# Row maxima in another bank, a product spread wider, its gate on other engines

## What was changed

Row maxima of all groups but the first are transposed at step 6 (was 12) into pV, the bank of the v2 product, under their own semaphores. The v2 product runs in the even steps 8 to 30. ScalarE copies it to SBUF in step 1 of the next group, GpSimd multiplies it by the gate, whose load is issued later. VectorE takes the row maximum at step 0 (was 4). Before the loop, VectorE reads the maxima of a group step ahead of the wait for that step's product, and squares one group later.

```diff
-AT_M, AT_OUT, AT_GATE = 12, 10, 26
+AT_M, AT_OUT, AT_V = 6, 10, 8
 def v2_at(j):
-    if j % 2 == 1 or not 2 <= j <= 22:
+    k, n = (j - AT_V) // 2, (32 - AT_V) // 2
+    if j % 2 == 1 or k < 0:
         return range(0)
-    first = 3 * (j // 2 - 1)
-    return range(first, min(first + 3, 32))
+    return range(32 * k // n, 32 * (k + 1) // n)
 def slot_jobs():
...
-            if j == AT_M and m + 1 < NG:
-                jobs.append(("M", m + 1))
 sync_prog:
             def spread_m(G):
-                e.wait_ge(s_Jc, job_no["M", G] + 1)
+                e.wait_ge(*((s_Jc, job_no["M", 0] + 1) if G == 0 else (s_mc, G)))
...
+            def load_rt(m):
+                (p, sq), Q, i = kq(m // 4), chunk_of(m), m % 2
                 if m >= 2:
-                    e.wait_ge(s_gv, m - 1)
+                    e.wait_ge(s_gm, m - 1)
                 e.wait_ge(s_ro, 16 * (Q + 1))
                 e.dma_start(rtq[i][:, :], r_sc[Q][:, p * 512:(p + 1) * 512]).then_inc(s_rt[i], 16)
...
+                if m + 1 < NG:
+                    load_rt(m + 1)
                 if m >= 1:
                     store_out(m - 1)
 gpsimd_prog, add_part(m):
+                e.wait_ge(s_gv, m + 1)
+                e.wait_ge(s_rt[i], 16 * (m // 2 + 1))
+                e.wait_ge(s_sc, 2 * m + 2)
+                e.tensor_tensor(gv[i][:, :], gv[i][:, :], rtq[i][:, :], ALU.mult).then_inc(s_gm, 1)
+                e.wait_ge(s_gm, m + 1)
                 e.wait_ge(s_xp[i], 16 * (m // 2 + 1))
-                e.wait_ge(s_gv, m + 1)
-                e.wait_ge(s_sc, 2 * m + 2)
                 e.tensor_tensor(xp[i][:, :], xp[i][:, :], gv[i][:, :], ALU.add).then_inc(s_gx, 1)
 tensor_prog, maxima(G), G > 0:
+                if G >= 2:
+                    e.wait_ge(s_gv, G - 1)
                 e.wait_ge(s_m8, G + 1)
-                e.transpose(pX[sl].ap().bitcast(BF)[0:8, 0:128], m8[G % 2][:, :], id_bf[:, :]).then_inc(s_J, 1)
+                e.transpose(pV.ap().bitcast(BF)[0:8, 0:128], m8[G % 2][:, :], id_bf[:, :]).then_inc(s_Mt, 1)
 product_v2(m_, 0):
                         e.wait_ge(s_gv, m_)
+                    if m_ + 1 < NG:
+                        e.wait_ge(s_mc, m_ + 1)
 scalar_prog:
+            def copy_v2(m_):
+                i = m_ % 2
+                e.wait_ge(s_V, m_ + 1)
+                if m_ >= 2:
+                    e.wait_ge(s_gx, m_ - 1)
+                e.activation(gv[i][:, :], pV[:, :], AF.Copy).then_inc(s_gv, 1)
...
+                if j == 1 and m_ >= 1:
+                    copy_v2(m_ - 1)
                 e.wait_ge(s_S, n + 1)
 vector_prog:
+            def square(Q, i):
+                e.wait_ge(s_rl, 8 * Q + i + 1)
...
             def copy_m(G):
...
-                e.tensor_copy(mrow[G % 2][:, :], pX[n % 2].ap().bitcast(BF)[0:8, 0:128]).then_inc(s_Jc, 1)
+                e.tensor_copy(mrow[G % 2][:, :], pV.ap().bitcast(BF)[0:8, 0:128]).then_inc(s_mc, 1)
-            def gate(m_):
...
-                e.tensor_tensor(gv[i][:, :], pV[:, :], rtq[i][:, :], ALU.mult).then_inc(s_gv, 1)
...
+                if g >= FIRST_A:
+                    prologue(2 * (g - FIRST_A))
+                    prologue(2 * (g - FIRST_A) + 1)
+                    kind, Q, i = group_at(g - 1)
+                    if kind == "k2" and Q == 7:
+                        square(Q, i)
+                    continue
                 kind, Q, i = group_at(g)
-                if g > FIRST_A:
-                    prologue(2 * (g - FIRST_A - 1))
-                    prologue(2 * (g - FIRST_A - 1) + 1)
                 e.wait_ge(s_g, g + 1)
...
-                    if j == 4 and m_ + 1 < NG:
+                    if j == 0 and m_ + 1 < NG:
                         row_max(m_ + 1)
...
-                    if j == AT_GATE:
-                        gate(m_)
```

More of the change, by code:

```diff
@@ L285, in build_program @@
         s_gv = sem("s_gv")
+        s_gm = sem("s_gm")
         s_gx = sem("s_gx")
+        s_Mt = sem("s_Mt")
+        s_mc = sem("s_mc")
         s_E = sem("s_E")
@@ L374, in load_v2 @@
             def load_v2(m):
-                (p, sq), Q, i = kq(m // 4), chunk_of(m), m % 2
+                Q, i = chunk_of(m), m % 2
                 if m >= 2:
@@ L454, in sync_prog @@
                     load_v2(0)
+                    load_rt(0)
             spread_m(0)
@@ L581, in round_m @@
                 if G >= 2:
-                    e.wait_ge(s_J, job_no["M", G - 2] + 1)
+                    e.wait_ge(*((s_J, job_no["M", 0] + 1) if G == 2 else (s_Mt, G - 2)))
                     e.wait_ge(s_eps, G - 1)
@@ L751, in maxima @@
             def maxima(G):
-                sl = slot_free(("M", G))
+                if G == 0:
+                    sl = slot_free(("M", 0))
+                    e.wait_ge(s_m8, 1)
+                    e.transpose(pX[sl].ap().bitcast(BF)[0:8, 0:128], m8[0][:, :], id_bf[:, :]).then_inc(s_J, 1)
+                    return
+                if G >= 2:
+                    e.wait_ge(s_gv, G - 1)
                 e.wait_ge(s_m8, G + 1)
-                e.transpose(pX[sl].ap().bitcast(BF)[0:8, 0:128], m8[G % 2][:, :], id_bf[:, :]).then_inc(s_J, 1)
+                e.transpose(pV.ap().bitcast(BF)[0:8, 0:128], m8[G % 2][:, :], id_bf[:, :]).then_inc(s_Mt, 1)
             def scores(n):
@@ L959, in scalar_prog @@
                     copy_o(n - LAG)
+            copy_v2(NG - 1)
             copy_o(32 * NG - 1)
@@ L1047, in search_b @@
                 dep(e.tensor_tensor(cur, cur, kc[:, :], ALU.max))
+            def square(Q, i):
+                e.wait_ge(s_rl, 8 * Q + i + 1)
+                if Q > 0 and i % 4 == 0:
+                    e.wait_ge(s_kao[i // 4], 16 * Q)
+                e.tensor_tensor(kact[:, i * QT:(i + 1) * QT], rl[i % 2][:, :], rl[i % 2][:, :],
+                                ALU.mult).then_inc(s_ka, 1)
             def block_max(G, i):
@@ L1069, in copy_m @@
             def copy_m(G):
-                n = job_no["M", G]
-                e.wait_ge(s_J, n + 1)
+                if G == 0:
+                    n = job_no["M", 0]
+                    e.wait_ge(s_J, n + 1)
+                    e.tensor_copy(mrow[0][:, :], pX[n % 2].ap().bitcast(BF)[0:8, 0:128]).then_inc(s_Jc, 1)
+                    return
+                e.wait_ge(s_Mt, G)
                 if G >= 2:
                     e.wait_ge(s_mw, 16 * (G - 1))
-                e.tensor_copy(mrow[G % 2][:, :], pX[n % 2].ap().bitcast(BF)[0:8, 0:128]).then_inc(s_Jc, 1)
+                e.tensor_copy(mrow[G % 2][:, :], pV.ap().bitcast(BF)[0:8, 0:128]).then_inc(s_mc, 1)
             def recip(m_):
@@ L1176, in vector_prog @@
                 elif kind == "k2":
[L1177 to L1183, removed]
+                    square(Q, i)
+            prologue(32)
             for m_ in range(NG):
```

## The computation

```python
xn = layernorm(x)
x = x + attn(xn, Wq, bq, Wk, bk, Wv, bv) + ffn(xn, W_r, W_k, W_v, mu_r, mu_k)

def attn(...):     # 16 heads of 64; blocks of 32 rows; the 1024 best block pairs are taken exactly
    low = Qmean @ Kmean.T * SCALE
    hi_mask = (low - row_max + band) >= threshold         # threshold by top_k
    hi = Q_block @ K_block.T * SCALE                      # for the chosen pairs
    max_vals = max of hi over a row                       # "row maxima"
    num = exp(hi - max) @ V  + exp(low ... ) @ Vmean      # both with corrections
    den = the sums of the same exponentials + 1e-6
    return num / den

def ffn(...):
    r = sigmoid(xr @ W_r.T)
    k_act = square(relu(xk @ W_k.T))
    return r * (k_act @ W_v.T)                            # "v2 product" and "gate"
```

## Where the time went without the edit

| what | value |
|---|---|
| time, median of 3 runs | 2256.58 us (2253.16 to 2392.68) |
| the profiled execution: its time, and its span on the slowest core | 2238.41 us, 2236.6 us |
| PE matmul busy | 2052.5 us (92%) |
| DVE (VectorE) busy | 1669.6 us (75%) |
| ACT (ScalarE) busy | 1505.1 us (67%) |
| POOL (GpSimd) busy | 576.1 us (26%) |
| chain that ended last, by engine | PE 67%, DVE 11%, issue 10%, DMA 8% |
| granted clock of PE, mean by core | 0.976 to 0.986 |

### One profiled run, no edit

How to read it: one execution, slowest core, us unless ns; L and a number is a source line. 1 busy time by engine, 2 the same in 40 slices (tenths; PEclk the granted TensorE clock), 3 DMA queues, 4 the chain that set the end, 5 groups by cost and what they waited for, 6 DMA issues and landing times.

```text
span 2236.6 us, 59016 instructions; the slowest of 8 cores (2208.5 to 2236.6 us)
## 1 busy us (share of the span) xinstructions
PE 2052.5 (92%) x18094; PEld 1205.6 (54%) x18094; DVE 1669.6 (75%) x1981; ACT 1505.1 (67%) x2755; POOL 576.1 (26%) x777
## 2 busy tenths in 40 slices
PE   0899999999986799999999999999999999999996
PEld 0444544444431356666666666666666666666664
DVE  2555246776743579989889888988898888888881
ACT  1455353444430378888888878888888888888887
POOL 1000000000000133334343333433333333334333
PEclk9999999999987899999999999999999999999999
DMA  9675141211240224243333242432424333243321
GB/s 172 165 189 152 55 107 64 86 67 76 86 121 19 72 76 123 75 120 98 99 98 104 93 116 80 115 99 87 120 70 127 98 98 100 78 119 96 98 70 53
DMA packets 177691, 220.39 MB, mean 99 GB/s; under 512 B 48244, under 2 KB 152820, under 8 KB 167668
## 3 DMA queue, kind: packets, MB, share of 16 engines
q1 hardware_dynamic: 166692, 189.87, 27.8%
q0 software_dynamic: 10704, 26.74, 5.8%
HBM read 169.89 MB, written 59.00 MB: 102 GB/s over the span
## 4 chain that ended last, share of the span: by engine, by line
PE 67%; DVE 11%; issue 10%; DMA 8%; ACT 2%; POOL 1%; SPq 0%; DVEq 0%; POOLq 0%; ACTq 0%
PE pG L763 16%; PE pX L745 15%; DVE bm L1056 9%; PE pG L700 8%; PE pG L775 8%; PE pG L719 5%; PE pG L725 5%; PE pG L712 5%; PE pG L794 3%; DMA xtile<-x 2%; DMA m_dram<-mrow 2%; DMA q_sc<-qst 1%; DMA k_sc<-qst 1%; ACT aT L957 1%; PE pG L783 1%
## 5 line engine op out<-in xcount | busy, mean ns | idle before, releaser
L1056 DVE TENSOR_REDUCE bm<-pX 128x2 f32<-128x1024 f32 x1024 | 1243.7, 1224 | 196.0 <-PE pX L745 133.8
L957 ACT ACTIVATE aT<-pG 128x512 bf16<-128x512 f32 x2048 | 1143.3, 597 | 234.1 <-PE pG L775 195.0
L763 PE MATMUL pG<-rhs,lhs 128*128 128x512 bf16 x2048 | 776.3, 379 | 35.4 <-ACT aT L957 29.9
L775 PEld LDWEIGHTS pG<-vt,aT 128*128 128x128 bf16 x8192 | 502.5, 97 | 329.3 <-issue 58.1
L745 PE MATMUL pX<-lhs,rhs 128*128 128x512 bf16 x2048 | 617.6, 383 | 61.5 <-DVE bm L1056 36.2
L775 PE MATMUL pG<-vt,aT 128*128 128x65 bf16 x8192 | 585.2, 194 | 2.0 <-ACT osum L943 1.5
L745 PEld LDWEIGHTS pX<-lhs,rhs 128*128 128x128 bf16 x2048 | 188.9, 97 | 179.0 <-issue 106.8
L529 POOL TENSOR_TENSOR rhs<-mb,bneg 64x512 bf16<-64x512 bf16 x128 | 132.7, 1037 | 542.2 <-DMA mb<-m_dram 331.6
L763 PEld LDWEIGHTS pG<-rhs,lhs 128*128 128x128 bf16 x2048 | 197.7, 97 | 78.5 <-issue 46.9
L794 PE MATMUL pG<-Wv,kac 128*128 128x128 bf16 x2048 | 230.4, 220 | 0.0
L700 PE MATMUL pG<-xnT,Wq 128*128 128x512 bf16 x512 | 119.4, 390 | 34.6 <-DVE xnT L995 29.8
(11 more groups left out here) (91 smaller groups left out, 1512.9 us busy)
## 6 DMA issues: line engine op xcount, KB each, us to landing
kac<-ka_sc SPq DMA_DIRECT2D x64, 1024.0 KB, 6.1
xp<-x SPq DMA_DIRECT2D x64, 256.0 KB, 3.4
out<-stage SPq DMA_DIRECT2D x64, 256.0 KB, 2.2
xtile<-x POOLq DMA_DIRECT2D x27, 512.0 KB, 4.6
v_sc<-vst SPq DMA_DIRECT2D x32, 260.0 KB, 2.1
vt<-v_sc SPq DMA_DIRECT2D x16, 520.0 KB, 4.7
q_sc<-qst SPq DMA_DIRECT2D x64, 128.0 KB, 2.4
k_sc<-qst SPq DMA_DIRECT2D x64, 128.0 KB, 2.2
```

The lines of the kernel that those rows point to most:

```text
L763: e.matmul(pG[n % 2][:, :], lhs[u % 2][h][:, k * 128:(k + 1) * 128], rhs[u % 2][h][:, qq * 512:(qq + 1) * 512], start=True, stop=True).the ...
L775: m = e.matmul(pO[:, t * 128:t * 128 + 65], aT[n % NAT][:, t * 128:(t + 1) * 128], vt[u % 2][:, k * 130 + h * 65:k * 130 + h * 65 + 65], s ...
L957: e.activation(aT[n % NAT][:, :], pG[n % 2][:, :], AF.Exp, scale=0.125).then_inc(s_e, 1)
L1056: e.tensor_reduce(bm[G % 2].rearrange("p (h x) -> p h x", h=2)[:, :, x:x + 1], pX[n % 2].rearrange("p (h k) -> p h k", h=2), axis=AX.X, op ...
```

## Timing with the edit

The edit saved 4.2% of the run time.

| | before | after |
|---|---|---|
| time, median (same chip) | 2255.74 us | 2161.11 us |
| ratio | | 0.9576, 95% interval 0.9554 to 0.9599 |
| the profiled execution, its time and its slowest core's span | 2238.41, 2236.6 us | 2157.99, 2156.1 us |

The kernel became 4.2% faster, 95 us by the medians. In the profiled execution after the change the two slowest cores had a granted clock of 0.94 in the first stage, which the change doesn't touch, and the others 0.975 to 0.984, so the stages are compared by the median of the eight cores of one profiled execution.

A forecast was written before the change was run, and what follows sets the result against it. The prediction took VectorE to pace the main loop. About 1.3 us times 62 groups gave 80 us, the steps before the loop 50 us; 2256 less 130 gave about 2126 us, range 2085 to 2185.

The forecast's parts named there:

- The stretch ahead of the loop: Sixteen steps before the loop: maxima read ahead run under the product, a step falls from 6.64 to about 3.5 us, 50 us.
- VectorE sets the pace: Main loop, 64 groups of 32 steps: VectorE's block maxima follow without gaps except at a few points, 22.42 us a group.
- the gate's removal: Main loop: the gate, 0.68 us a group, leaves VectorE and saves about 0.60 us net.
- The stall of VectorE behind the small copy of the transposed maxima: Main loop: transposed maxima leave the two-slot bank, so VectorE's 0.73 us wait in each group should vanish.
- The earlier maxima: Groups with a prefill: maxima six steps earlier remove the low exponential's wait, say 1 us in one group of four.
- ScalarE's copy: Start of each group: an added copy of about 0.6 us near the output copy gives back 0.3 us of gain.
- The way to a slower time: Loop: GpSimd's chain before PE's transpose makes PE wait some 2 us a group, about 2260 us; over 2% slower: 0.02.

## Looking back

### Why the prediction was right in its sign and too large in its size

The measured 2161 us lie inside the stated range of 2085 to 2185 us and the direction is right, though one term of the forecast 130 us, some 37 us from the gate, came to nothing.

- **Main cause of the result.** Two independent gains add up to the 98 us by which the medians of the two stages fell. In the sixteen steps before the loop, VectorE now reads the maxima under the product instead of after it: 100.4 us became 45.7 us, and the kernel before with this part alone has the same 45.6 us and an unchanged loop (1470.0 us). In the loop, 1470.1 us became 1426.5 us, and the earlier transpose of the row maxima, in a bank that the block scores don't use, gives all of that and more: with the transpose back in a slot of the block scores the loop took 1457.1 us, so the bank gives 30.6 us, and with it in a slot at step 12, not 6, 1493.9 us, so the earlier step gives 36.8 us. The move of the gate multiply from VectorE to ScalarE and GpSimd takes 30.4 us back while the maxima are late (1463.5 us without it); undone in the finished kernel, it gives 8.7 us.

- **The stretch ahead of the loop: right, with some luck in the size.** Forecast 50 us, measured 54.7. The 6.64 us a step that the forecast started from was read on one of the two slowest cores of this stretch, where 65.5 us went; the median core had 6.3 us a step (100.4 over 16). And a step fell to 2.6 us and not 3.5, in part because PE also ran faster: on core 2 its granted clock was 0.83 while it waited for the maxima between the products (between its levels of 1.2 and 2.4 GHz), and 1.00 (2.4 GHz) once it ran through, so the same matmuls were busy for 43.28 us and not 61.07. On the eight cores it was 0.74 to 0.84 before and 0.94 to 1.00 after. The Trainium skill, in "TensorE: Matmul & The Clock Gate", section "What's actually happening", says that the throttled state is the default and that activity releases it; the trace agrees in that the clock rose when the idle time went.

- **The step that failed: "VectorE sets the pace" in the loop.** The prediction read the block maxima as following one another without gaps, and credited the gate's removal with 0.60 us in each group, 37 us in all. Nothing came of it. With the gate put back on VectorE the loop took 1417.8 us against 1426.5, and with the transpose late and in a slot of the block scores 1463.5 against 1493.9; with the maxima cut to 693 ns from 1225 it took 1426.5 us, the same. A joined row hid the gaps: six maxima in 7.67 us are 1.29 us apart, while two can start 1.12 us apart. What paces two steps, by the trace, is a chain without slack through one of the two score banks: 597 ns for the exponential, 145 ns to the next score matmul, 377 ns for it, 152 ns to the next exponential, 1.27 us together, before and after. The check was in the trace before: there too three took 3.77 us, which is 1.27 us apart, but the four after the gate took 4.86 us, 1.21 us apart, as the engine caught up what the gate had delayed.

```profile
1103.59 0.68 DVE L1086 TENSOR_TENSOR gv<-pG,rtq 128x512 f32<-128x512 f32 x1
1104.19 4.86 DVE L1056 TENSOR_REDUCE bm<-pX 128x2 f32<-128x1024 f32 x4
...
1110.96 3.77 DVE L1056 TENSOR_REDUCE bm<-pX 128x2 f32<-128x1024 f32 x3 [0.15 <-PE pX L745]
```

- **The stall of VectorE behind the small copy of the transposed maxima: right, somewhat too large.** Forecast 0.73 us a group, measured 0.49 (30.6 us over 62 groups with the transpose put back in a slot); a wait of 0.21 us stays.

- **The earlier maxima: right, and about the right size against the kernel before.** Forecast about 1 us in one group of four, some 15 us, from the low exponential's wait for GpSimd. That wait is nearly gone (2.2 us over the loop on the median core, against 14.3 before). Moving the transpose from step 12 to 6 is worth more, 36.8 us, with the gate on GpSimd, because it also undoes most of what the longer chain there costs: with the maxima late the wait grows to 23.2 us and this loop is 23.8 us slower than before. The prediction had no such term.

- **ScalarE's copy: the forecast cost of 0.3 us a group** (19 us) was of the right kind. In the finished kernel undoing the whole move of the gate gave 0.14 us a group (8.7 us over 62), and with the maxima late 0.49 us (30.4 us).

- **The sum.** 50 + 80 gave 130 us. The parts measured 54.7 + 43.6 us, less 5.3 us in the first stage, which differs from execution to execution; the slowest cores give 95 us. Without the 37 us of the gate the forecast of the loop would have been 43 us, which is what it gave; that is in part luck, since the own bank gave 30.6 us where 45 were forecast, and the other parts together gave 13 us (36.8 and 6.5 less 30.4) where they were forecast to cost 3.

- **The way to a slower time,** GpSimd's longer chain in front of the transpose, didn't come in the changed kernel. With late maxima GpSimd's chain did hold up the loop, but through the low exponential, and the kernel was still faster than before.

- **What stays open.** That the chain of exponential and score matmul sets the 1.27 us of two steps is read from the trace; no run changed it, as a third score bank would. VectorE is excluded by the halved maxima, and the amount of PE's work by pairs of steps without the v2 product, which take 1.27 us like those with it. About half of the pairs of steps take longer than 1.30 us, among them those in which ScalarE also copies an output (1.67 to 1.69 us), exponentiates the low scores (1.51 us) or copies the v2 product (1.45 us); what each of these adds was not isolated.

### What to carry to other kernels

An engine with rows that look unbroken isn't yet the one that paces: compare its start-to-start time with the shortest one that the same instruction shows anywhere in the trace, or cut its work in half and see whether the time moves. Where two engines hand work to each other in order, look for the wait that one of them puts ahead of work that is already there; reading first and waiting after took 55 us out of 100 here, at no cost. A move that frees an engine with slack is paid by the engine that receives it; here undoing it makes the finished kernel's loop 8.7 us shorter still. And a stall can be paid twice: after one of 2.7 us TensorE stood at half of its clock for 3.4 us here.

### What the runs showed of the hardware

- Two reductions of 128x1024 from PSUM, 1.23 us each, take 2.35 us together: the second starts 1.12 us after the first, before the first one's recorded end.
- Half of the columns (128x512) take 693 ns and not half of 1225: if 512 columns cost the difference of 532 ns each time, a fixed part of about 160 ns is left, an estimate from these two sizes.
- The multiply of 128x512 by a bf16 operand takes 1157 ns on GpSimd, less than the sum of two f32 operands there (1269 ns). On VectorE, with one operand in PSUM, it took 680 ns.
